# Reordering the opening of a two-block Swin kernel, and building block 1's bias tables beside block 0's MLP

### What is the reference?

```python
def swin_block_fn(x, shift, mask, ...):          # called with shift 0, then shift 3
    y = layer_norm(x, ln1_g, ln1_b)              # roll by -shift
    wins = windows of 7x7 tokens                 # 49 tokens, 16 windows per image
    q, k, v = (wins @ qkv_w + qkv_b)             # 8 heads of 8 channels
    attn = q @ k.T * 8 ** -0.5 + bias_tab[REL_IDX] + mask
    out = softmax(attn) @ v @ proj_w + proj_b    # roll back
    x = x + out
    z = gelu(layer_norm(x, ln2_g, ln2_b) @ fc1_w + fc1_b)
    return x + (z @ fc2_w + fc2_b)
# then: cov of groups of 16 channels, 5 Newton steps to its inverse root,
# out = gamma * (whitening @ (x - mean)) + beta
```

### What does the change do?

In the opening the first norm stands ahead of the rounding of constants, `f_xc(0)` ahead of `offsets`, and the variance of half 1 and the norms of halves 1 and 2 are taken earlier. Only pair 1 of the transposes stays ahead of the first scores, and V comes behind them. Pairs 3, 4 and 5 are turned in step 0, pair 6 in step 1 and pair 7 in step 2 (before: 2, 3, 4 in the start and 5, 6, 7 in step 0). The banks change with it. The tables of block 1, built in steps 5 to 8 of block 0 before, are built in seven pieces behind the second residual of each pair in block 0's MLP.

```diff
-        TBANK = [PS[1], PS[2]] * 3 + [bA] * 4 + [bA, bO] * 3
+        TBANK = [PS[1], PS[2]] + [bA] * 4 + [bA, bO] * 3 + [bO] * 4
 # ScalarE, step
                 if f:
-                    for i in range(5, PAIRS):
-                        window_order(i)
+                    window_order(3)
+                    window_order(4)
+                elif base == 0 and g < 3:
+                    window_order(5 + g)
                 if ahead > 2:
                     square(G + 3)
                     variance(G + 3, 1 - u)
+                if f:
+                    window_order(5)
 # ScalarE, start of block 0
+                    window_order(1)
                     act.wait_ge(s_zero, 3)
                     evac_v(0, 0, True)
-                    for i in range(2, 5):
-                        window_order(i)
+                    square(2)
+                    window_order(2)
+                    variance(2, 0)
+                    evac_k(p, 1, True)
+                    evac_q(p, 1, 1, 1)
             square(1, bO)
+            variance(1, 1, True)
 # VectorE, step 0 and start
-                    anorm(G + 2, u, {3: lambda: rowmax(G + 1, 0)})
+                        anorm(2, 0, {2: lambda: spread_max(0)})
+                        rowmax(1, 0)
-                anorm(base + 1, 1, {3: lambda: rowmax(base, 0), 6: lambda: rowmax(base, 1)}, not base, bX if base else bO)
-                split_max(base)
-                spread_max(base)
+                    anorm(1, 1, {5: lambda: rowmax(0, 0)}, True, bO)
+                    rowmax(0, 1)
+                    split_max(0)
 # VectorE, tables of block 1
-                elif g < 9:
-                    table(1, g - 5)
+            def tables_one(q):
+                if q == 0:
+                    table(1, 0, "n")
+                elif q == 1:
+                    table(1, 0, "t")
+                elif q == 2:
+                    table(1, 1, "n")
+                elif q == 3:
+                    table(1, 1, "t")
+                elif q == 4:
+                    table(1, 2, "n")
+                    table(1, 3, "n")
+                elif q == 5:
+                    table(1, 2, "t")
+                elif q == 6:
+                    table(1, 3, "t")
+                    nc.vector.memset(btmp[:, 0:1], 0.0).then_inc(s_btab, 1)
                     mresidual(2 * q + 1)
                     if q == 0:
                         residual(p, blk, base, HALVES - 1, mY)
+                    if blk == 0:
+                        tables_one(q)
 # TensorE, step
-                    for i in range(5, PAIRS):
-                        to_channels(i)
+                    to_channels(3)
+                    to_channels(4)
+                elif blk == 0 and g < 3:
+                    pe.wait_ge(osb_done, 2 * G)
+                    to_channels(5 + g)
...
+                if first and blk == 0:
+                    to_channels(5)
...
+                if blk == 0 and 0 < g < 3:
+                    pe.wait_ge(s_tpcp, 2 * (6 + g))
                 pv(G, 0, u, first and blk == 0)
 # TensorE, start of block 0
+                    to_channels(1)
+                    pe.wait_ge(s_round, 1)
+                pe.wait_ge(s_btab, blk + 1)
+                scores(p, blk, 0, base, 0)
+                if blk == 0:
+                    pe.wait_ge(s_tpcp, 4)
+                    f_v(p, 0)
+                scores(p, blk, 0, base, 1, lambda i: (max_done, 4 * base + 1 + i))
...
+                    f_xc(0, 2)
+                    to_channels(2)
+                    pe.wait_ge(q_done, 1)
+                    f_var(2)
+                    pe.wait_ge(s_tpcp, 6)
+                    f_k(p, 1, 1)
+                    pe.wait_ge(var_used, 3)
+                    maxt(0)
+                    f_q(p, 1, bO)
```

More of the change, by code:

```diff
@@ L593, in start @@
                     variance(base + 1, 1)
+                    evac_k(p, base + 1, True)
+                    square(base + 2)
+                    evac_q(p, base + 1, 1, base // 2 + 1)
+                    variance(base + 2, 0)
                 else:
-                    variance(1, 1, True)
+                    window_order(1)
                     act.wait_ge(s_zero, 3)
                     evac_v(0, 0, True)
-                    for i in range(2, 5):
-                        window_order(i)
[L600 to L603, removed]
+                    square(2)
[3 more added lines that the diff above has]
+                    evac_q(p, 1, 1, 1)
             window_order(0)
@@ L608, in _ @@
             variance(0, 0, True)
-            window_order(1)
             square(1, bO)
+            variance(1, 1, True)
             act.wait_ge(s_prep, NFOLD - 1)
@@ L780, in table_turned, with table @@
                                             ps[0:BIASR, 0:HEADS * NTOK].rearrange("p (m g a) -> p g a m", g=2, a=TILES4)))
-            def table(k, t):
+            def table(k, t, part="nt"):
                 p, variant, pair = P[k], t // 2, t % 2
@@ L793, in table @@
                 few = btmp[:, 0:BANK // 2]
[L794 to L800, removed]
+                if "n" in part:
+                    tlink(nc.vector.tensor_tensor(heads(few, 4), heads(tabn[k][:, :], 4),
+                                                  maskn[:, t:t + 1, :].to_broadcast([BIASR, 4, NTOK]), ALU.add))
+                    tlink(nc.vector.tensor_copy(bn, banks(few, 2)))
+                if "t" in part:
+                    tlink(nc.vector.tensor_tensor(heads(btmp[:, :]), heads(tabt[k][:, :]),
+                                                  maskt[:, t:t + 1, :].to_broadcast([BIASR, HEADS, NTOK]), ALU.add))
+                    tlink(nc.vector.tensor_copy(bt, banks(btmp[:, :])))
+                    tlink(nc.vector.tensor_tensor(bt[64:BIASR], banks(btmp[64:BIASR, :]), bt[64:BIASR].bitcast(F32),
+                                                  ALU.subtract))
             def root(g, v, used, link, after={}):
@@ L875, in step @@
                 if first:
-                    anorm(G + 2, u, {3: lambda: rowmax(G + 1, 0)})
+                    if base:
+                        anorm(G + 2, u, {3: lambda: rowmax(G + 1, 0)})
+                    else:
+                        anorm(2, 0, {2: lambda: spread_max(0)})
+                        rowmax(1, 0)
                 else:
@@ L897, in start @@
                     dve.wait_ge(fc1_ready, 2 * base)
-                anorm(base + 1, 1, {3: lambda: rowmax(base, 0), 6: lambda: rowmax(base, 1)}, not base, bX if base else bO)
-                split_max(base)
-                spread_max(base)
+                    anorm(base + 1, 1, {3: lambda: rowmax(base, 0), 6: lambda: rowmax(base, 1)})
+                    split_max(base)
+                    spread_max(base)
+                else:
+                    anorm(1, 1, {5: lambda: rowmax(0, 0)}, True, bO)
+                    rowmax(0, 1)
+                    split_max(0)
             def block_one(g):
@@ L922, in _ @@
             fold_weights(0, PS[0])
+            anorm(0, 0, first=True)
             rounded()
-            anorm(0, 0, first=True)
             table_rows(0, PS[0])
@@ L960, in _ @@
                 m_root(1, {4: lambda: recip(G, 1)})
-                if blk == 0:
-                    nc.vector.memset(lt[:, 0:1], 0.0).then_inc(s_btab, 1)
                 residual(p, blk, base, HALVES - 2, mY)
@@ L1205, in step @@
                         if blk == 0 and first:
-                            pe.wait_ge(s_tpcp, 2 * PAIRS)
+                            pe.wait_ge(s_tpcp, 12)
                     f_k(p, G + 2, u)
@@ L1225, in start @@
                 base, p = HALVES * blk, P[blk]
+                pe.wait_ge(k_done, base + 1)
                 if blk:
-                    pe.wait_ge(k_done, base + 1)
                     f_v(p, 0)
@@ L1231, in start @@
                     f_var(base + 1)
+                    pe.wait_ge(gelu_done, 2 * base)
                 else:
+                    to_channels(1)
[6 more added lines that the diff above has]
+                scores(p, blk, 0, base, 1, lambda i: (max_done, 4 * base + 1 + i))
+                pe.wait_ge(v_done, 2 * base + 2)
+                if blk:
+                    f_k(p, base + 1, 1)
+                    pe.wait_ge(relay_done, 2)
+                    f_xc(blk, base + 2)
+                    pe.wait_ge(var_used, base + 2)
+                    maxt(base)
+                    pe.wait_ge(mres_done, base)
+                    f_q(p, 1, bO)
+                    pe.wait_ge(rx_done, base + 1)
+                    f_var(base + 2)
+                else:
+                    f_xc(0, 2)
+                    to_channels(2)
                     pe.wait_ge(q_done, 1)
[L1234 to L1237, removed]
+                    f_var(2)
                     pe.wait_ge(s_tpcp, 6)
[L1239 to L1261, removed]
+                    f_k(p, 1, 1)
+                    pe.wait_ge(var_used, 3)
+                    maxt(0)
+                    f_q(p, 1, bO)
```

(7 more changed lines are left out.)

### What did one profiled run look like?

How to read it: one execution, slowest core, us unless ns; L and a number is a source line. 1 busy time by engine, 2 the same in 40 slices (tenths; PEclk the granted TensorE clock), 3 DMA queues, 4 the chain that set the end, 5 groups by cost and what they waited for, 6 DMA issues and landing times.

```text
span 773.1 us, 27058 instructions
## 1 busy us (share of the span) xinstructions
PE 696.2 (90%) x11574; PEld 413.3 (53%) x11574; DVE 529.9 (69%) x918; ACT 359.7 (47%) x628; POOL 203.6 (26%) x505
## 2 busy tenths in 40 slices
PE   5779999999999998999579999999999977999777
PEld 3445666656565654343235656666656543344567
DVE  4555888899988666776547878888888545782123
ACT  3354444545454456574235545554544454664200
POOL 5000222112311212457201212221221114797000
PEclk9878999999999999999779999999999998999859
DMA  7400121112211211000001111211211110000004
GB/s 187 107 25 25 58 67 58 48 58 62 64 49 58 69 38 47 1 1 1 21 22 61 56 49 59 73 54 59 66 59 50 58 39 22 2 1 1 2 23 144
DMA packets 47628, 37.57 MB, mean 49 GB/s; under 512 B 28564, under 2 KB 47124, under 8 KB 47508
## 3 DMA queue, kind: packets, MB, share of 16 engines
q1 hardware_dynamic: 46352, 33.90, 14.9%
q10 hardware_dynamic: 1156, 1.94, 0.7%
HBM read 18.15 MB, written 4.01 MB: 29 GB/s over the span
## 4 chain that ended last, share of the span: by engine, by line
PE 33%; DVE 6%; issue 4%; DMA 4%; ACT 2%; SPq 2%; POOL 0%; DVEq 0%; POOLq 0%; ACTq 0%
PE psum L1053 32%; DVE nmax L839 2%; DMA dpk<-osb 2%; ACT pt L547 2%; DMA dens<-rpk 2%; PE psum L1495 1%; SPq L296 1%; SPq L304 1%; DVE XW L949 0%; SPq L326 0%; DVE ly L824 0%; DVE lt L823 0%; ACT osb L554 0%; DVE kexp L1025 0%; DVE lt L822 0%
## 5 line engine op out<-in xcount | busy, mean ns | idle before, releaser
L437 POOL TENSOR_TENSOR att<-osb,rec 128x392 f32<-128x392 f32 x64 | 70.0, 1093 | 377.0 <-DMA rec<-dens 377.0
L839 DVE TENSOR_REDUCE nmax<-psum 113x16 f32<-113x784 f32 x128 | 117.5, 959 | 50.9 <-PE psum L1053 50.8
L547 ACT ACTIVATE pt<-psum 113x784 f32<-113x784 f32 x128 | 98.6, 824 | 91.9 <-PE psum L1053 91.8
L1053 PE MATMUL psum<-bt,rows_r 117*113 117x392 f32 x256 | 76.1, 401 | 3.5 <-DVE nmax L839 1.2
L865 DVE RECIPROCAL rpk<-dpk 64x49 f32<-64x49 f32 x64 | 28.9, 452 | 58.9 <-DMA dpk<-osb 56.4
L506 ACT ACTIVATE lv<-psum,epsc 128x392 f32<-128x392 f32 x32 | 18.8, 588 | 99.5 <-PE psum L1053 98.2
L1053 PE MATMUL psum<-pt,vbd 113*32 113x49 f32 x4096 | 60.0, 209 | 4.6 <-ACT osb L554 4.4
L1053 PE MATMUL psum<-kexp,qsb 32*49 32x196 f32 x2048 | 60.8, 345 | 0.0
L1053 PEld LDWEIGHTS psum<-pt,vbd 113*32 113x32 f32 x4096 | 50.8, 110 | 16.4 <-issue 15.2
L397 POOL TENSOR_TENSOR XW<-XW,wcol 128x49 f32<-128x49 f32 (+5 forms) x200 | 55.4, 315 | 11.1 <-DVE XW L949 11.0
L1053 PE MATMUL psum<-bn,rows_r 53*113 53x392 f32 x256 | 45.7, 412 | 13.9 <-DVE nmax L839 11.4
(11 more groups left out here) (180 smaller groups left out, 1207.7 us busy)
## 6 DMA issues: line engine op xcount, KB each, us to landing
rec<-dens SPq DMA_DIRECT2D x64, 196.0 KB
kexp<-ksb SPq DMA_DIRECT2D x128, 49.0 KB
qexp<-qsb SPq DMA_DIRECT2D x128, 49.0 KB, 2.3
XW<-x_dram SPq DMA_DIRECT2D x14, 196.0 KB, 4.2
out_dram<-XW SPq DMA_DIRECT2D x14, 196.0 KB, 2.5
dpk<-osb SPq DMA_DIRECT2D x64, 12.2 KB
dens<-rpk SPq DMA_DIRECT2D x64, 12.2 KB, 2.4
conb<-c_all_dram ACTq DMA_DIRECT2D x1, 760.0 KB, 7.0
```

The costliest lines, as they stand in the source:

```text
L437: nc.gpsimd.tensor_tensor(att[:, 4 * part:4 * part + 4, :], osb[part][:, :].rearrange("p (a n) -> p a n", a=4), rec[part][:, :].rearrange( ...
L547: nc.scalar.activation(pt[grp][:, b:b + 2, :], SC[0:KROWS, b:b + 2, 0:BANK], ACT.Exp)\
L839: nc.vector.tensor_reduce(nmax[:, b:b + 2, grp, :], SC[0:KROWS, b:b + 2, 0:BANK].rearrange("p a (k m) -> p a k m", m=NTOK), AX.X, ALU.max, ...
L1053: return nc.tensor.matmul(o, a, b, start=start, stop=stop, **k)
```

### How fast was the old version?

| what | value |
| --- | --- |
| measured, median of 3 (lowest to highest) | 770.79 us (769.69 to 773.36) |
| the profiled execution, its own time | 774.88 us |
| its span in the profile | 773.1 us |
| TensorE busy | 696.2 us (90%) |
| VectorE busy | 529.9 us (69%) |
| ScalarE busy | 359.7 us (47%) |
| granted TensorE clock, mean | 0.954 of full |
| one table of block 1 on VectorE, `bn` part | 0.352 + 0.264 us |
| one table of block 1 on VectorE, `bt` part | 0.568 + 0.365 + 0.565 us |
| tables of block 1 built from, to | 150.7 us, 200.3 us |

### Faster or slower?

Run time went down by 1.1%.

The changed kernel takes 763.14 us (median of 6, 758.59 to 769.50), the kernel before 770.76 us (median of 6, 769.69 to 773.36). The ratio is 0.9894, with a 95% interval of 0.9853 to 0.9935: 1.06% faster, about 8 us. Two of its executions there fell in a slower state and are left out of the ratios.

What follows compares the result with a forecast made beforehand. The prediction took the kernel to be bound by TensorE nearly everywhere, except in the opening and the tables of block 1. It summed -1.5 - 3 + 1 + 0.7 = -2.8 us to 768.0 us, between 763 and 772.

Steps and rivals of the forecast that it cites:

- The opening's term, -1.5 us: Block 0's opening through step 2: earlier scores, about 4 us kept after step 0, 1 and 2 us given back; net -1.5 us.
- The spread of the transposes: Steps 1 and 2: pairs 6 and 7 fall where TensorE is full and share one bank, giving back 1 us and 2 us.
- The tables in the steps, -3 us: Block 0's four table-holding steps: moving block 1's tables out saves about 0.8 us each, -3 us.
- The tables beside the MLP, +1 us: Block 0's MLP: VectorE fits the N part (0.6 us), not quite the turned part (1.5 us), four times: +1 us.
- the last one ahead of block 1's first norm, +0.7 us: End of block 0's MLP: the last table precedes block 1's first norm, on TensorE's path, costing +0.7 us.
- The two table terms together: Block 1's tables moved from steps to MLP: -3 us, +1 us and +0.7 us, together -1.3 us.
- The case for a slower kernel: MLP and steps 1 and 2: turned tables delay roots 1.6 us each, steps lose 3 us each; about 777 us, slower chance 0.09.

### Why was the prediction wrong?

It forecast 768.0 us, 2.8 us faster, as a sum of four terms: -1.5 us for the opening, -3 us for the tables out of the steps, +1 us for them beside the MLP, +0.7 us for the last one ahead of block 1's first norm. The kernel came to 763.14 us against 770.76 us, with a ratio of 0.9894 (0.9853 to 0.9935). In what follows, the lead at a mark is how much earlier VectorE writes one product there, in one trace of each kernel; two traces with the same opening differ by 0.7 to 0.8 us in it at the sixth half.

**The main cause, which the sum left out: TensorE's clock in the opening.** In the kernel before, the granted clock stood at its lower level of 1.2 GHz for about 13.6 us between 30 and 47 us and for 6.9 us between 57 and 64 us; the changed kernel has it at 2.4 GHz through both stretches. With the order of the kernel before kept, but for one wait, and idle matmuls (their results are read by nobody) put into TensorE's waits, the clock stayed up from 30 us on, the kernel was 6.7 us ahead by the sixth half and its time changed by a ratio of 0.9882 (0.9836 to 0.9929). By the ratios that is as much as the whole change brings. The prediction looked at the waits, not at the clock's line, though the page before shows 8, 7, 8 tenths there, ahead of a long row of nines.

**The opening's term, -1.5 us, is the step that failed.** It counted only the shorter chain of waits. The first scores were put at about 28 us and came at 27.56. The first transposed scores were to come 5 us earlier and came 9.8 us earlier; the idle matmuls alone, in the old order, brought them forward by 4.4 us, so about 5.4 us are the order's, as forecast, and the rest is the clock. At the end of step 0 about 4 us were to be left; it was 12.8 us, of which the idle matmuls alone give 6.5. The tables play no part: the new opening run alone has a lead of 10.9 us at the sixth half and a ratio of 0.9875 (0.9820 to 0.9929), against 10.1 us and 0.9894 with the moved tables. Set beside the 6.7 us of the clock alone, some 3.4 to 4.2 us remain for the shorter chain, an estimate, since it takes the two parts as adding up; so that part was mis-sized by 2 to 3 us, and the clock was missing. The term also doesn't follow from its own numbers: 4 us kept, less 1 and 2 us given back, is 1 us, not 1.5.

**The spread of the transposes** was counted as a loss of 3 us in steps 1 and 2, and that came: the lead fell from 12.8 to 9.4 us there, and step 3 gave 1.4 us of it back. What was missing is what it saves. With all five remaining pairs in step 0 instead, the clock was at its lower level for most of 10.4 us in that step (mean 0.52), the lead at the end of step 0 was 6.8 us in place of 12.8, and the ratio was 0.9942 (0.9910 to 0.9974). With idle matmuls between these five pairs the clock was 1.00 there and the ratio 0.9838 (0.9791 to 0.9885). So what the copies cost is about the same in one step or in three, and the spread pays through the clock.

**The tables in the steps, -3 us:** too large. They were priced from TensorE's idle time per step, 0.8 us, times four. Moved alone, they shortened three steps from 46.74 to 44.75 us and made the fourth longer, 17.42 against 15.82 us; over the four that is 0.4 us, not 3. In the fourth VectorE waits 3.79 us for a transfer where it had worked at a table before. The changed kernel has the same: 45.61 us for the three, 17.62 us for the fourth with a wait of 4.00 us, and nothing gained over the four (63.23 against 62.56 us). Why that transfer lands later than it is wanted wasn't tried.

**The tables beside the MLP, +1 us, and the last one ahead of block 1's first norm, +0.7 us:** right. Timed from the first residual addition that VectorE does in the MLP to the last, this part went from 65.44 to 67.28 us, and to 67.20 us with the tables moved alone. VectorE had 1.3 us free in each 8.1 us pair, and a turned table takes 1.6 us.

**The two table terms together** were forecast at -1.3 us. Moved alone, the tables gave a ratio of 1.0001 (0.9965 to 1.0038), an interval of about 3 us to either side, which excludes neither that nor zero. Its trace shows no gain in the sum: 0.4 us from the steps against 1.8 us for the MLP.

**The case for a slower kernel,** about 777 us, was priced as 4 x 1.6 + 0.7 + 2 - 3, but its words have steps 1 and 2 lose 3 us each, which is 6 and not 2. It didn't come: the MLP lost 1.8 us in all, and the lead at the end of step 2 was 9.4 us.

What stays open: the runs don't say how long or how deep a wait must be for the clock to fall. The lead of 10.1 us at the sixth half was 8.4 us at the last half of block 0, 6.5 us at block 1's first and 9.9 us at the end of the span. The MLP explains the second fall; the rest is no more than single executions differ: block 1's steps, the same code in all seven kernels, took 229.8 to 238.4 us in the seven traces. So the worth of the change is read from the ratios, and the leads only say where it arises.

### What carries over to other kernels?

Read the granted clock slice by slice before pricing a change in a part where TensorE waits, and check it against the duration of a matmul that comes again elsewhere, since between 21 and 30 us here the clock's column read 1.00 over matmuls at half speed. A row of waits can cost twice, once as idle time and once as matmuls at half speed behind them. Where the order can't be mended, matmuls into unused PSUM columns during the waits are a cheap trial, and they also separate the worth of the clock from the worth of the new order. Work taken off an engine in a full step is gained only if the engine doesn't wait for something else in its place.

### What did the runs show of the hardware?

The waits behind which the clock fell were short. TensorE in the kernel before, timeline around the first fall:

```profile
31.91 0.62 PE L1053 MATMUL psum<-bn,rows_r 53*113 53x392 f32 x4 [1.76 <-issue]
32.46 0.95 PE L1053 MATMUL psum<-kexp,qsb 32*49 32x196 f32 x32
...
37.09 1.58 PE L1053 MATMUL psum<-kexp,qsb 32*49 32x196 f32 x32
```

The same 32 records take 0.95 us ahead of the fall and 1.58 us behind it. The fall comes at about 33.2 us (0.80 mean between 32 and 34 us, 0.50 from there on), and the longest idle stretch in the microseconds ahead of it is 1.76 us. With five pairs of transposes in step 0 the clock fell at about 44 us although no single wait of TensorE in the 8 us ahead was over 0.9 us; between 44.00 and 54.40 us it was busy 8.02 of 10.40 us there, at a mean clock of 0.52. The changed kernel has such a wait too, 0.88 us long, ahead of its row at 44.83 us, and keeps the clock, so no single wait tells the two apart. A reader of busy shares alone would call the stretch with five pairs three quarters full. The Trainium skill, page "TensorE: Matmul & The Clock Gate", section "HAM oscillation — how this bites in real kernels", describes a kernel whose waits for transfers, of about 3 to 5 us between bursts of matmuls, bring it back to the lower clock. This case's traces agree in kind but not in size: the longest wait shortly ahead of each fall was 1.76, 1.03 and 0.89 us, and most of these waits were for ScalarE's copies.

That matmuls with no reader are enough to hold the clock, and pay for themselves, was shown twice: a ratio of 0.9882 (0.9836 to 0.9929) in the kernel before, and 0.9838 (0.9791 to 0.9885) against 0.9942 (0.9910 to 0.9974) with five pairs in step 0.
